# Keys and values computed inside the state-mixing stage and kept in DRAM

**Profiler page.** How to read it: one execution, slowest core, us unless ns; L and a number is a source line. 1 busy time by engine, 2 the same in 40 slices (tenths; PEclk the granted TensorE clock), 3 DMA queues, 4 the chain that set the end, 5 groups by cost and what they waited for, 6 DMA issues and landing times.

```text
span 1604.8 us, 24550 instructions
## 1 busy us (share of the span) xinstructions
PE 1182.3 (74%) x8208; PEld 569.8 (36%) x8208; DVE 1268.8 (79%) x2159; ACT 970.1 (60%) x1081; POOL 798.5 (50%) x766
## 2 busy tenths in 40 slices
PE   0221488969997764887777877887888788788796
PEld 0121244434444321333333433443433344343342
DVE  6999777936656645999999999989999989999121
ACT  4775486724444763676666777766677766777120
POOL 2343000002235003777777787777777766877420
PEclk9655699989997985567677899998999999999899
DMA  8110320023215743555555555567556566655432
GB/s 339 40 36 3 126 91 1 1 92 112 65 39 159 215 147 115 184 175 173 173 166 166 183 188 178 177 189 231 186 179 191 183 204 199 196 187 165 132 95 89
DMA packets 248310, 231.55 MB, mean 144 GB/s; under 512 B 25217, under 2 KB 200321, under 8 KB 247170
## 3 DMA queue, kind: packets, MB, share of 16 engines
q1 hardware_dynamic: 236226, 225.77, 43.9%
q10 hardware_dynamic: 11968, 4.33, 1.0%
HBM read 146.02 MB, written 84.02 MB: 143 GB/s over the span
## 4 chain that ended last, share of the span: by engine, by line
POOL 35%; issue 16%; PE 6%; DVE 3%; ACT 1%; DMA 0%; POOLq 0%; SPq 0%; DVEq 0%; ACTq 0%
POOL at_ET L1577 26%; POOL at_nbias L1568 4%; PE at_pG L1441 3%; PE at_pG L1424 2%; DVE at_SS L1481 2%; POOL at_HT L1618 2%; POOL at_ON L1586 1%; DVE at_EW L1490 1%; POOL X L1595 0%; ACT at_E L1668 0%; POOL at_rstd L1606 0%; POOL at_wp L1562 0%; POOL at_OT L1626 0%; DVE X L1527 0%; DMA at_wp<-in_Wp 0%
## 5 line engine op out<-in xcount | busy, mean ns | idle before, releaser
L1481 DVE TENSOR_SCALAR_CACHE_REDUCE at_SS<-at_pS,NQS 128x1024 f32<-128x1024 f32 x512 | 634.4, 1267 | 48.6 <-PE at_pS L1352 47.5
L1668 ACT ACTIVATE at_E<-at_SS,at_nbias 128x2048 uint8<-128x2048 f32 x256 | 512.6, 2002 | 263.8 <-POOL at_nbias L1568 263.5
L1577 POOL CAST at_ET<-at_EP 128x2048 f16<-128x2048 uint8 x256 | 483.6, 1889 | 13.2
L1352 PE MATMUL at_pS<-KT,at_QT 128*128 128x512 bf16 x1024 | 367.9, 447 | 112.0 <-DVE at_SS L1481 92.0
L1365 PEld LDWEIGHTS at_pO<-VI,at_ET 128*128 128x128 f16 x4096 | 170.4, 100 | 266.4 <-POOL at_ET L1577 154.4
L1365 PE MATMUL at_pO<-VI,at_ET 128*128 128x32 f16 x4096 | 184.7, 181 | 73.1 <-POOL at_ET L1577 52.4
L1424 PE MATMUL at_pG<-X 128*128 128x512 f16 x704 | 201.6, 388 | 1.9 <-DVE X L1518 1.9
L1490 DVE STREAM_TRANSPOSE at_EW<-at_E 128x512 uint32<-128x512 uint32 x256 | 180.9, 707 | 7.3 <-ACT at_E L1668 7.3
L1568 POOL TENSOR_SCALAR at_nbias<-at_low 128x1 f32<-128x1 f32 x256 | 73.5, 287 | 207.3 <-DVE at_SS L1481 196.4
L1352 PEld LDWEIGHTS at_pS<-KT,at_QT 128*128 128x128 bf16 x1024 | 72.1, 101 | 198.8 <-DVE at_SS L1481 132.4
L796 PE MATMUL kv_pKV<-kv_wkv,kv_CT 128*128 128x512 f32 x256 | 114.7, 602 | 9.6 <-DMA kv_CT<-in_ctx_values 9.6
(11 more groups left out here) (205 smaller groups left out, 1603.2 us busy)
## 6 DMA issues: line engine op xcount, KB each, us to landing
e_scratch<-at_EW SPq DMA_DIRECT2D x256, 256.0 KB, 2.1
at_EP<-e_scratch SPq DMA_DIRECT2D x256, 256.0 KB, 3.0
X<-up_scratch SPq DMA_DIRECT2D x44, 256.0 KB, 3.2
X<-down_scratch SPq DMA_DIRECT2D x88, 128.0 KB, 2.9
f_raw<-in_w SPq DMA_DIRECT2D x12, 704.0 KB, 4.3
qr_raw<-in_w SPq DMA_DIRECT2D x12, 704.0 KB, 10.1
wkv_rawW<-in_w SPq DMA_DIRECT2D x2, 4096.0 KB, 19.8
q_scratch<-qr_QT SPq DMA_DIRECT2D x48, 128.0 KB
```

The source lines that it names most:

```text
L1352: ins = nc.tensor.matmul(pS[:, half, 512 * w:512 * w + 512], QT[:, i, :], g.KT[:, head_of(u), lo:lo + 512], start=True, stop=True)
L1481: nc.vector.tensor_scalar(SS[:, u % RING, half * HALF:(half + 1) * HALF], pS[:, half, :], g.NQS[:, q, h:h + 1], None, ALU.mult, ALU.min, a ...
L1577: nc.gpsimd.tensor_copy(ET[:, r].rearrange("p g k (a j) -> p g k a j", a=4), EP[:, r].bitcast(U8).rearrange("p (a g j k) -> p g k a j", a= ...
L1668: nc.scalar.activation(E[:, u % 2, :], SS[:, u % RING, :], ACT.Exp, bias=nbias[:, h:h + 1], scale=-1.0, accum_out=total[:, q % 2, h:h + 1] ...
```

**Starting point.**

| what | before |
|---|---|
| time, median of 3 runs (lowest to highest) | 1607.22 us (1606.34 to 1611.61) |
| the profiled execution, its own time | 1606.82 us |
| span of its trace | 1604.8 us |
| PE, DVE, ACT, POOL busy in the span | 1182.3, 1268.8, 970.1, 798.5 us |
| mean granted clock of PE, as a share of full speed | 0.854 |
| bytes moved | 231.55 MB, mean 144 GB/s |

**Computes.**

```python
x = x + tanh(g_xattn[0]) * _L0_xattn_ref(..., _layernorm(x), ctx_2048)      # state mixing
x = x + tanh(g_ffn[0])   * _L0_ffn_ref(_layernorm(x), L0_ffn_w1, L0_ffn_w2)
x = x + tanh(g_xattn[1]) * _L1_xattn_ref(_layernorm(x), ctx_2048, Wq, bq, Wkv, bkv, Wp, bp)
x = x + tanh(g_ffn[1])   * _L1_ffn_ref(_layernorm(x), L1_ffn_w1, L1_ffn_w2, L1_ffn_w3)

# inside _L1_xattn_ref
kv = (cond @ Wkv + bkv).reshape(1, -1, 2, H, hd)
k = _fq_sym(k, axis=-1)      # 127 steps of the largest size in a row of a head
v = _fq_sym(v, axis=2)       # 127 steps of the largest size in a column
```

**Patch.**

- The stage of keys and values is gone. Its 16 tiles are made one per slot in the stage of the state mixing, whose loop is now written out in slots. The context columns that the mixing loads serve the keys too; columns for the values are loaded beside them.
- Turned keys go to a DRAM scratch tensor, 128 columns for each slot, and values to another. The stage of queries loads both back, head by head for the keys, before and between its other loads; it also takes over the norm factors and the loads of Wq, bq and bp.
- The weights of the first feed-forward part are no longer held whole: they come in 16 pieces of 1 MB, each read twice, once for its mean size and once to be rounded, by ACT alone.
- The bias of keys and values is no longer added by DVE. POOL splits it into three bfloat16 pieces, which stand in rows 0, 32 and 64 of a blank tile, and PE adds it by one product with ones ahead of each product of float32. DVE reads the keys from PSUM, and ACT copies the values out of PSUM.
- The mixer's buffers are fewer: three of W, two banks of turned exponentials in place of four.

```diff
-def wkv_mixer(nc, g, ctx_cols, w1, w2):
+def mixer_keys_and_values(nc, g, ctx_cols, ctx_values, w1, w2, Wkv, bkv, kt_scratch, v_scratch):
...
-    UR = 4
-    LAGU = 2
+    UNITS_M = 2 * B
+    WR, NR, VR = 3, 4, 4
...
+            load_context(0)
+            sp.dma_start(bias, bkv.rearrange("(a n) -> a n", a=1).broadcast_to([P, 2 * D])).then_inc(bias_in, 16)
+            load_values(0)
+            load_weights(1)
+            load_weights(0)
+            load_values(1)
+            load_context(1)
+            load_raw(0)
+            load_raw(1)
+            for s in slots:
+                if unit(s - 1):
+                    r = (s - 1) % VR
+                    sp.wait_ge(v_kept, s)
+                    sp.dma_start(v_scratch[s - 1], V[:, r, :]).then_inc(v_out[r], 16)
+                if unit(s - 4):
+                    m = s - 4
+                    sp.wait_ge(kt, m + 1)
+                    sp.dma_start(kt_scratch[:, :, m * P:(m + 1) * P], KTS[:, m % 2]).then_inc(kt_out[m % 2], 16)
...
+            pool.wait_ge(bias_in, 16)
+            pool.wait_ge(bias_step, 1)
+            nc.gpsimd.tensor_copy(rows_bias[0:1, :], bias[0:1, :]).then_inc(bias_step, 1)
+            pool.wait_ge(bias_step, 2)
+            nc.gpsimd.tensor_copy(piece, bias).then_inc(bias_step, 1)
+            pool.wait_ge(bias_step, 3)
+            nc.gpsimd.tensor_tensor(bias, bias, piece, ALU.subtract).then_inc(bias_step, 1)
+            pool.wait_ge(bias_step, 4)
+            nc.gpsimd.tensor_copy(rows_bias[32:33, :], bias[32:33, :]).then_inc(bias_step, 1)
...
+            def product_of(out, bias_columns, rows, columns):
+
+                nc.tensor.matmul(out[:], ones[:], rows_bias[:, bias_columns:bias_columns + D], start=True, stop=False)
+                for c in range(DC):
+                    ins = nc.tensor.matmul(out[:], rows(c), wkv[:, c, columns:columns + D], start=False, stop=(c == DC - 1))
+                return ins
+
+            for s in slots:
+                if unit(s + 1):
+                    turn(s + 1)
...
+                if unit(s - 3):
+                    turn_outputs(s - 3)
+                if unit(s):
...
+                    if s:
+                        pe.wait_ge(vabs, s)
+                    product_of(pV, D, lambda c: CV[:, s % 2, c, :], D).then_inc(v_summed, 1)
...
+                    if s:
+                        pe.wait_ge(kq, s)
+                    product_of(pK, 0, lambda c: C[:, b % 2, c, half * P:(half + 1) * P], 0).then_inc(k_summed, 1)
...
-                    nc.vector.tensor_tensor(KF[:], pKV[:, i, 0:D], bias[:, 0:D], ALU.add).then_inc(kf, 1)
-                    nc.vector.tensor_tensor(row_tile(v.V, n), pKV[:, i, D:2 * D], bias[:, D:2 * D],
-                                            ALU.add).then_inc(vf, 1)
...
+                if n < HEADS:
+                    sp.dma_start(g.KT[:, n, :], kt_scratch[:, n, :]).then_inc(kt_in, 16)
...
+            sp.dma_start(v.wq[:], Wq).then_inc(wq_in, 16)
+            sp.dma_start(v.bq[:], bq.rearrange("(a n) -> a n", a=1).broadcast_to([P, D])).then_inc(bq_in, 16)
+            for k in range(4):
+                sp.dma_start(v.V[:, 4 * k:4 * k + 4, :],
+                             v_scratch[4 * k:4 * k + 4].rearrange("n p d -> p n d")).then_inc(v_in[k], 16)
```

More of the change, by code:

```diff
@@ L243, in wkv_mixer @@
+        kp0, kr1, kp1, kp2, k_turned, kt = (t.sem(k) for k in ("kp0", "kr1", "kp1", "kp2", "k_turned", "kt"))
+        v_summed, v_kept, vabs, vmax = (t.sem(k) for k in ("v_summed", "v_kept", "vabs", "vmax"))
         ln_vector, ln_scalar, ln_ready = norm_factors(nc, g, t)
         block = t.block()
[L246 to L255, removed]
@@ L257, in in_range, with unit, load_context, load_values @@
-        def in_range(b):
-            return not isinstance(b, int) or 0 <= b < B
+        by_head = lambda a: a.rearrange("p (h d) -> p h d", h=HEADS)
+        spread = lambda a: a.rearrange("p (h o) -> p h o", o=1).broadcast_to([P, HEADS, HD])
+        flat = [w.rearrange("p c n -> p (c n)") for w in (w1, w2)]
+        slots = range(-1, UNITS_M + 4)
+        def unit(u):
+            return 0 <= u < UNITS_M
         @block.sync
         def _(sp):
[L262 to L270, removed]
+            def load_context(b):
+                if b >= 2:
+                    sp.wait_ge(ev_ready, 2 * b - 2)
+                    sp.wait_ge(k_summed, 2 * b - 2)
+                sp.dma_start(C[:, b % 2], ctx_cols[:, :, b * S:(b + 1) * S]).then_inc(c_in[b % 2], 16)
+            def load_values(n):
+                if n >= 2:
+                    sp.wait_ge(v_summed, n - 1)
+                sp.dma_start(CV[:, n % 2], ctx_values[:, :, n * P:(n + 1) * P]).then_inc(cv_in[n % 2], 16)
+            def load_raw(i):
+                if i >= 2:
+                    sp.wait_ge(spent, i - 1)
+                k, part = divmod(i % 8, 4)
+                sp.dma_start(raw[:, i % 2, :], flat[k][:, part * PART:(part + 1) * PART]).then_inc(raw_in[i % 2], 16)
+            def load_weights(half):
+                sp.dma_start(wkv[:, :, half * D:half * D + D], Wkv[:, :, half * D:half * D + D]).then_inc(wkv_in[half], 16)
+            load_context(0)
[16 more added lines that the diff above has]
+                    sp.dma_start(kt_scratch[:, :, m * P:(m + 1) * P], KTS[:, m % 2]).then_inc(kt_out[m % 2], 16)
+                if 0 <= s < 3:
+                    load_raw(2 * s + 2)
+                if s >= 0 and unit(s + 2):
+                    load_values(s + 2)
+                if s >= 1 and s % 2 and (s + 3) // 2 < B:
+                    load_context((s + 3) // 2)
+                if 0 <= s < 3:
+                    load_raw(2 * s + 3)
+                if s == 4:
+                    load_raw(8)
+                    load_raw(9)
+                if ROUND_AT <= s < ROUND_AT + 6:
+                    load_raw(10 + s - ROUND_AT)
+            for r in range(VR):
+                sp.wait_ge(v_out[r], UNITS_M // VR * 16)
+            for r in range(2):
+                sp.wait_ge(kt_out[r], UNITS_M // 2 * 16)
@@ L310, in _ @@
             act.wait_ge(coef_ready, 1)
[L312 to L369, removed]
@@ new lines, in grow, with invert @@
+            def grow(b):
+                if b >= 2:
+                    act.wait_ge(turned, 2 * b - 2)
+                for k in range(TB):
+                    n = b * TB + k
+                    ins = nc.scalar.activation(EK[:, b % 2, k, :], g.X[:, n, :], ACT.Exp,
+                                               bias=g.shift[:, n:n + 1], scale=g.rstd[:, n:n + 1])
+                ins.then_inc(ek_ready, 1)
+            def invert(u):
+                act.wait_ge(nd_ready, u + 1)
+                if u >= 2:
+                    act.wait_ge(y_ready, u - 1)
+                nc.scalar.activation(R[:, u % 2], ND[:, u % NR, 1], ACT.Ln).then_inc(logs, 1)
+                act.wait_ge(logs, u + 1)
+                nc.scalar.activation(R[:, u % 2], R[:, u % 2], ACT.Exp, scale=-1.0).then_inc(inverted, 1)
@@ new lines, in scale_turned @@
+            def scale_turned(u):
+                act.wait_ge(turned, u + 1)
+                if u >= WR:
+                    act.wait_ge(nd_ready, u - WR + 1)
+                    act.wait_ge(firsts, u - WR + 1)
+                for k, factor in ((0, 2), (1, 1)):
+                    for c in range(2):
+                        cc = 2 * (u % 2) + c
+                        ins = nc.scalar.activation(W[:, u % WR, k, 1, c, :], pT[:, u % 2, c, :], ACT.Copy,
+                                                   scale=coef[:, factor, cc:cc + 1])
+                ins.then_inc(ekt_ready, 1)
@@ new lines, in size, with round_part @@
+            def size(i):
+                k, part = divmod(i, 4)
+                act.wait_ge(raw_in[i % 2], i // 2 * 16 + 16)
+                nc.scalar.activation(g.W0[:, k, part * PART:(part + 1) * PART], raw[:, i % 2, :], ACT.Abs,
+                                     accum_out=sums[:, k, part:part + 1]).then_inc(spent, 1)
+            def round_part(i):
+                k, part = divmod(i - 8, 4)
+                whole = raw[:, i % 2, :]
+                act.wait_ge(raw_in[i % 2], i // 2 * 16 + 16)
+                nc.scalar.activation(whole, whole, ACT.Copy, bias=ROUND, scale=small[:, 1, k:k + 1]).then_inc(shifted, 1)
+                act.wait_ge(shifted, i - 7)
+                nc.scalar.activation(g.W0[:, k, part * PART:(part + 1) * PART], whole, ACT.Sign,
+                                     bias=g.minus_round[:]).then_inc(spent, 1)
@@ new lines, in _ @@
+            grow(0)
+            for s in slots:
+                if unit(s - 1):
+                    n, r = s - 1, (s - 1) % VR
+                    act.wait_ge(v_summed, n + 1)
+                    if n >= VR:
+                        act.wait_ge(v_out[r], n // VR * 16)
+                    nc.scalar.copy(V[:, r, :], pV[:]).then_inc(v_kept, 1)
+                    if n:
+                        act.wait_ge(vmax, n)
```

(194 more changed lines are left out.)

310 lines of the change are left out of this document (81 added, 229 removed).

**Outcome.** Run time went down by 1.2%.

| what | before | after |
|---|---|---|
| time, median of 4 runs (lowest to highest) | 1606.78 us (1604.74 to 1611.61) | 1586.41 us (1583.02 to 1588.54) |
| ratio | | 0.9883, 95% interval 0.9863 to 0.9902 |
| the profiled execution, its own time / span | 1606.82 / 1604.8 us | 1588.54 / 1586.4 us |
| mean granted clock of PE | 0.854 | 0.869 |
| bytes moved | 231.55 MB | 260.96 MB |

What follows compares the result with a forecast made beforehand. It took DVE to bound the mixing stage and PE the stage of keys and values. Its terms, -144 + 48 + 15 + 10 + 14 = -57 us, gave about 1550 us, range 1520 to 1592 us.

Steps and rivals of the forecast that it cites:

- The removed stage: Stage of keys and values, first load to the next stage's first load: 144.1 us, all serial, would go.
- DVE's work on the keys: Merged stage: DVE's work on keys, without bias additions and the first weight's rounding, comes on top of the mixer's: +48 us.
- waits and sharing at 15 us: Merged stage: in-order waits and slower DVE beside POOL, with ACT and POOL also well used, cost some 15 us, an estimate.
- The start: Start of the merged stage: POOL makes the bias pieces before its first product, about 10 us.
- The query stage: Query stage takes over norm factors, loads of its weights, and keys and values back from DRAM: 14 us more.
- The strongest way to a slower kernel: Merged stage: PE stays at its lower clock, needs 270 us against about 140; kernel near 1618 us; chance of slower 0.06.

**Why the forecast of 1550 us was too low.**

The forecast took 144.1 us for the stage of keys and values that disappears and gave back 87: 10 for the bias pieces at the start, 48 for DVE's work on the keys and 15 for in-order waits and for DVE slowed beside POOL (63 for the loop of the merged stage), and 14 in the query stage. Measured, 125.6 us came back: 9.2 at the start, 75.6 in the loop, 16.3 at the end of the merged stage, 23.6 in the query stage and 0.9 in the rest. The kernel took 1586.41 us in place of 1606.78.

- **The removed stage: right.** 144.1 us are gone, and the feed-forward part after the merged stage is unchanged (172.0 and 171.2 us).
- **DVE's work on the keys: right in kind.** DVE's busy time in the loop rose by 54.7 us against 48 forecast. The 48 was read from 125 us of the old stage, in which DVE was busy for 74.8 us; over its whole 144.1 us it was busy for 79.4, which would have made the term about 53. With three of PE's four products per tile and POOL's second and third key pieces left out, but DVE's work whole, the loop was still 39.4 us longer than before, with DVE busy in 161.4 of its 165.4 us. This is the largest single part of what came back.
- **The failed step: waits and sharing at 15 us, and nothing for the end.** The forecast treated the merged stage as a sum of DVE's busy time with a small addition, because PE and POOL had room. They had room on average, but not at the moments that counted. With the same products and key pieces left out, the loop was 36.1 us shorter and the end 7.8 us. So the term of 15 us stood against 36.1 us in the loop, as far as leaving work out can show it. DVE waited 20.6 us for the keys' products: PE could start a tile only after DVE had emptied the one PSUM bank for them, and behind such waits it ran part of the products at its lower clock, so that a tile's keys took 4.9 to 6.4 us in place of 3.6. With three of four products alone left out the wait fell to 3.3 us and the stage by 21.1. POOL's second and third key pieces cost another 20.9 us, through longer DVE instructions and waits. How much of PE's part is the bank and how much the clock was not separated.
- **The end, for which the sum had no term.** From the first scan of the last unit to the end the stage took 34.3 us, where it had taken 18.1. The removed stage's last tiles no longer drained in a stage of their own; they drained here. Without the last two tiles of keys and values it took 19.5 us, and the merged stage was 16.3 us shorter.
- **The start: right.** DVE's first scan came 9.2 us later behind POOL's bias pieces, against 10 forecast.
- **The query stage: too small.** It grew by 23.6 us against 14. ACT's waits for raw weight slices rose from 6.6 to 27.0 us beside 8.4 MB of keys and 4.2 MB of values coming back from DRAM. Without the keys' reload the stage was 14.6 us shorter, and about 19 us by the estimate that leaves out the blanking, which held the end of that run.
- **The strongest way to a slower kernel happened only in part.** The forecast feared that PE would stay at its lower clock. Its mean granted clock in the merged loop was 0.88, with PE busy in 148 of 202 us, against 0.61 in the mixing loop of before, with PE busy in 27 of 126 us. It fell where PE had waited for the bank; an estimate of what that cost DVE is 10 us of the 20.6.

The main cause of the measured outcome: a stage of 144.1 us bound by PE was laid over one bound by DVE, and 101.1 us of it came back there. Of these, 9.2 are the start, 39.4 are DVE's work on the keys in the loop, 36.1 are DVE held up there by PE's products and POOL's pieces (what leaving these out gave back), and 16.3 are the end, in which the last key tiles pass through five engines. Another 23.6 us came back in the query stage, most of it for the reload of the keys. Against the forecast, the loop took 12.6 us more, the end 16.3 and the query stage 9.6.

**What to carry to other kernels.**

When one stage is laid over another, add up the bound engine's work, but price three more things from the trace: each buffer that only one engine can free and another must wait for, the way of the last tile through all engines once the loop has ended, and the return trip of what is parked in DRAM, in the stage that loads it. Here they made the difference between a forecast gain of 57 us and one of 20. An engine that waits for a buffer may also come back at a lower clock: PE's float32 products of a tile of keys took up to 6.36 us behind such a wait, and 3.60 us at a granted clock of 1.00.

DVE's busy time is not its work alone where POOL runs beside it; compare the mean of the same instruction with and without POOL before busy times are summed. An experiment that blanks a tile with POOL must do so where DVE has nothing to do and where no stage waits for its end: the same blanking held the queries up for 14 us when it came early, and the next stage for 4 to 5 us, an estimate, when it came late.

**What the runs showed of the hardware.**

An instruction of POOL can hold an instruction of DVE for its whole length. A blanking of 13.76 us held two DVE instructions on 128x16 elements, which by themselves take 0.17 us, for 14.74 and 13.79 us; the first of them had begun 0.95 us ahead of it, beside POOL's product before. In the merged stage the rounding of the keys shows the same in small:

```profile
83.82 3.17 POOL L366 TENSOR_TENSOR mx_W<-mx_W,mx_C 128x512 f32<-128x512 f32 x2 [7.22 <-ACT mx_W L431]
84.09 1.76 DVE L624 TENSOR_TENSOR VM<-mx_VA,VM 128x512 f32<-128x512 f32 x1
...
85.78 1.48 DVE L626 TENSOR_SCALAR mx_KF<-mx_KF 128x512 f32<-128x512 f32 x1
```

Beside POOL's two products the running maximum took 1.76 us and the rounding 1.48; in a slot without POOL beside them they took 0.68 and 0.42. DVE instructions with an operand in PSUM did not change (the scaling of the keys 679 ns with POOL's pieces and 678 ns without). The Trainium skill, page "SBUF — State Buffer", section "SBUF: two separate sides", says that the two engines share a port pair as an exclusive lock, held for the whole instruction, and not as divided bandwidth, and that on DVE's side it concerns instructions in a mode with two ports or with two inputs in SBUF. The trace agrees on the holding: the tiny instructions waited for all of the 13.76 us. It agrees too that not every DVE instruction is held: a reduction of 128x512 elements, with one input, took 0.69 us beside POOL's products just ahead of the blanking, and 0.69 us without POOL.

Some of POOL's instructions became longer too: its subtraction of key pieces took a mean of 1394 ns in the merged stage, where it had taken 1154 ns in the stage of its own. That DVE held it is not shown; POOL's product for the mixing took 1568 ns, and 1643 before.
